# A graph network kernel: mask and maximum moved ahead in a row tile's last step, and two products of one step exchanged

### What is the reference?

```python
def _L0_gnn_ref(x, adj, W1, W2):          # _gc_layer: concat([x, adj @ x]) @ W
    h = relu(_gc_layer(x, adj, W1))
    return relu(_gc_layer(h, adj, W2))

def _L1_gnn_ref(x, S, W, U):              # S: 4096 x 4096, x: 4096 x 256
    S = S + eye(n)
    h = x @ W
    scores = h @ U @ h.T
    mask = S > 0
    att = softmax(where(mask, scores, -inf), axis=-1) * mask
    return (S * att) @ h

x = layernorm(x + _L0_gnn_ref(x, adj, W1, W2))
x = layernorm(x + _L1_gnn_ref(x, adj, W, U))
```

### Which lines change?

In VectorE's step, the remainder of a turned chunk becomes a function of its own. In steps 7 and 15 it is called after the mask, the maximum and the negated maximum; in all others it stays first. The row sums (steps 0 and 8) and the additions to the rows (steps 7 and 15) move behind the mask and the bias of the next chunk. In TensorE's step, the bounced product stands ahead of the turned one, which matters where a step has both. The code behind the loop (`late`) is not changed.

```diff
@@ VectorE @@
-            def turning(k, s):
+            def turned_low(k, s):
                 if of_pe(s, 9) and live(k, s, 9):
                     dve.wait_ge(turned_hi, nth_turn(k, s, 9) + 1)
                     low(turned[:, LO, :], turnP[:, :], turned[:, HI, :].bitcast(F32)).then_inc(turned_lo, 1)
+
+            def turning(k, s):
                 if not of_pe(s, DMA_FLIP) and live(k, s, DMA_FLIP):
...
             def step(k, s):
+                if s % NC < NC - 1:
+                    turned_low(k, s)
                 turning(k, s)
-                if s % NC == 0 and of_tile(k, s, 2):
-                    row_sums(2 * k + s // NC - 2, s // NC)
-                if s % NC == 7 and of_tile(k, s, 2):
-                    n, r = 2 * k + s // NC - 2, s // NC
-                    dve.wait_ge(x1_in[r], 16 * k)
-                    dve.wait_ge(pe_av_done, len(TURNED) * (n + 1))
-                    add_rows(n, r)
                 if live(k, s, 0):
...
+                if s % NC == NC - 1:
+                    turned_low(k, s)
                 if live(k, s, -1):
                     mask_bias(k, s, 1)
+                if s % NC == 0 and of_tile(k, s, 2):
+                    row_sums(2 * k + s // NC - 2, s // NC)
+                if s % NC == 7 and of_tile(k, s, 2):
+                    n, r = 2 * k + s // NC - 2, s // NC
+                    dve.wait_ge(x1_in[r], 16 * k)
+                    dve.wait_ge(pe_av_done, len(TURNED) * (n + 1))
+                    add_rows(n, r)
@@ TensorE @@
+                if not of_pe(s, DMA_AV) and live(k, s, DMA_AV):
+                    a = (s - DMA_AV) % BODY
+                    pe.wait_ge(flipped_lo, nth_bounce(k, s, DMA_AV) + 1)
+                    values(accP[a // NC], a % NC, flip[:, nth_bounce(0, s, DMA_AV) % 2, :, :]).then_inc(dma_av_done, 1)
                 if of_pe(s, PE_AV) and live(k, s, PE_AV):
...
                     values(accP[a // NC], c, turned).then_inc(pe_av_done, 1)
-                if not of_pe(s, DMA_AV) and live(k, s, DMA_AV):
-                    a = (s - DMA_AV) % BODY
-                    pe.wait_ge(flipped_lo, nth_bounce(k, s, DMA_AV) + 1)
-                    values(accP[a // NC], a % NC, flip[:, nth_bounce(0, s, DMA_AV) % 2, :, :]).then_inc(dma_av_done, 1)
```

### What did one profiled run look like?

How to read it: one execution, slowest core, us unless ns; L and a number is a source line. 1 busy time by engine, 2 the same in 40 slices (tenths; PEclk the granted TensorE clock), 3 DMA queues, 4 the chain that set the end, 5 groups by cost and what they waited for, 6 DMA issues and landing times. The chain is left out here.

```text
span 1657.8 us, 28491 instructions
## 1 busy us (share of the span) xinstructions
PE 1624.9 (98%) x8164; PEld 1360.0 (82%) x8164; DVE 1099.7 (66%) x2483; ACT 732.6 (44%) x1439; POOL 586.5 (35%) x510
## 2 busy tenths in 40 slices
PE   8999999999999999999999999999999999999997
PEld 6888888888888888888878888888888888888876
DVE  5555454554566656665576787887887777887775
ACT  5554444454444444444324344344344344344343
POOL 0000000000000000000037677677777777777773
PEclk9999999999999999999999999999999999999999
DMA  7655555555556665666856666656666656666651
GB/s 291 221 198 188 186 191 179 189 202 189 206 188 222 206 212 179 219 219 212 297 205 198 206 197 198 211 191 198 206 196 200 213 190 199 211 191 199 205 183 53
DMA packets 195520, 333.33 MB, mean 201 GB/s; under 512 B 21520, under 2 KB 117264, under 8 KB 194576
## 3 DMA queue, kind: packets, MB, share of 16 engines
q1 hardware_dynamic: 188704, 317.02, 58.0%
q10 hardware_dynamic: 6768, 15.73, 2.5%
HBM read 272.11 MB, written 60.56 MB: 201 GB/s over the span
## 5 line engine op out<-in xcount | busy, mean ns | idle before, releaser
L436 DVE TENSOR_TENSOR adj_parts<-adj_raw,adj_parts 128x512 fp32r<-128x512 f32 x512 | 349.7, 691 | 315.4 <-ACT adj_parts L297 314.7
L297 ACT ACTIVATE adj_parts<-adj_raw 128x512 fp32r<-128x512 f32 x512 | 320.7, 631 | 392.8 <-PE aggP L574 389.5
L968 POOL TENSOR_TENSOR pm<-pm,adj 128x512 f32<-128x512 f32 x252 | 336.7, 1349 | 89.5 <-ACT pm L1054 80.1
L285 POOL TENSOR_TENSOR rstd<-veps,neg_half 128x1 f32<-128x1 f32 x32 | 18.0, 562 | 816.4 <-DVE veps L524 816.4
L973 POOL TENSOR_TENSOR flip_parts<-flip_raw,flip_parts 128x512 fp32r<-128x512 f32 x155 | 206.7, 1333 | 133.0 <-ACT flip_parts L1060 131.3
L1153 DVE CUSTOM_DVE_ANT_0 pm<-scoreP,bias 128x512 f32<-128x512 f32 x256 | 175.9, 687 | 100.3 <-PE scoreP L1261 92.2
L1054 ACT ACTIVATE pm<-pm,nmax 128x512 f32<-128x512 f32 x256 | 182.3, 713 | 110.5 <-DVE nmax L1162 110.5
L1276 PE MATMUL accP<-node_x,flip_parts 128*128 128x512 f32 x620 | 230.6, 406 | 0.0
L572 PE MATMUL aggP<-adj_parts,node_x 128*128 128x512 f32 x512 | 201.4, 393 | 7.7 <-DVE adj_parts L436 7.7
L1259 PE MATMUL scoreP<-node_h,q 128*128 128x512 f32 x512 | 204.5, 399 | 1.7 <-PEq L69 1.7
L572 PE MATMUL aggP<-adj_parts,node_h 128*128 128x512 f32 x512 | 202.2, 395 | 0.0
(11 more groups left out here) (180 smaller groups left out, 2654.3 us busy)
## 6 DMA issues: line engine op xcount, KB each, us to landing
adj_raw<-adjT SPq DMA_DIRECT2D x256, 512.0 KB, 3.4
adj<-adjN SPq DMA_DIRECT2D x128, 512.0 KB, 3.6
zd<-adj SPq DMA_DIRECT2D x155, 256.0 KB, 2.2
flip_raw<-zd SPq DMA_DIRECT2D x620, 64.0 KB, 2.1
x1T<-src_parts ACTq DMA_DIRECT2D x7, 1024.0 KB, 8.6
node_h<-x1T SPq DMA_DIRECT2D x14, 512.0 KB, 6.3
src_raw<-xT SPq DMA_DIRECT2D x8, 512.0 KB, 4.7
h1T<-outT ACTq DMA_DIRECT2D x8, 512.0 KB, 3.3
```

The costliest lines, as they stand in the source:

```text
L297: return nc.scalar.activation(out, value, ACT.Copy)
L436: return nc.vector.tensor_tensor(out, value, high.bitcast(F32), ALU.subtract)
L968: return nc.gpsimd.tensor_tensor(pm[:, slot(a), :], pm[:, slot(a), :], adj[:, a, :], ALU.mult)
```

### How fast was the old version?

| What | Value |
|---|---|
| Median of 3 runs | 1658.75 us (1658.49 to 1658.97) |
| The profiled execution's own time, its span | 1659.66 us, 1657.8 us |
| TensorE busy, whole span | 1624.9 us (98%) |
| VectorE, ScalarE, GpSimd busy | 66%, 44%, 35% |
| TensorE busy from 1200 to 1400 us | 197.70 of 200 us, granted clock 1.00 |
| VectorE busy from 1200 to 1400 us | 155.30 of 200 us |
| Mask and maximum (L1153), mean | 687 ns, 256 times |
| VectorE's block transpose (L1127), near 1223 us | 0.70 us |

### Faster or slower?

New time over old: 1.0031, so close to no change.

The changed kernel took 1663.64 us (median of 8 runs, 1662.15 to 1664.41) against 1658.62 us before (8 runs, 1657.47 to 1658.97): a ratio of 1.0031, with a 95% interval of 1.002 to 1.0041. It is slower by 5.0 us, and the forecast range ended at 1661.5 us. The profiled span went from 1657.8 to 1662.1 us.

What follows compares the result with a forecast made beforehand. The prediction took TensorE to set the pace in the attention half, busy 197.7 of 200 us. A gain of 1.5 us over 15 pairs against 1.3 to 1.7 us at the end summed to no change: 1658.6 us, range 1655.0 to 1661.5.

Steps and rivals of the forecast that it cites:

- The earlier mask: Attention half, step 0 after step 15: negated maximum about 1.4 us sooner; weighted-chunk wait, 0.3 or 0.4 us with handover, goes.
- The remainder of chunk 6: Step 0 after step 15: remainder moves behind transpose and mask; TensorE waits 0.85 us where it lost 0.5 us.
- The two nearly cancel: Per pair of tiles: 0.9 us lost before, 0.85 or less after; gain taken as 0.1 us, 1.5 us over 15 pairs.
- The end of the loop: Loop's end: remainder about 1.7 us later, with the bounced product and work behind it; about 1.3 to 1.7 us paid once.
- the other side: TensorE's waits: shorter handover, nearly all 15 us but the end goes; about 1650 us; chance of over 0.2% faster 0.20.

### Why was the prediction wrong?

The forecast was no change, 1658.6 us and at most 1661.5 us; the changed kernel took 1663.64 us, against 1658.62 us before.

In what follows a body is 16 steps, which go through two row tiles. The remainder is the low part of a chunk that TensorE has turned: VectorE forms it, and TensorE's turned product waits for it. The bounced product is that of a chunk turned by way of the DMA.

**The main cause: the row sums moved out of idle time into a chain that TensorE waits for.** In steps 0 and 8 of a body VectorE reduces and inverts a tile's sums, 0.27 us for the two small operations. Before, that came ahead of the mask, which waits about 2 us for TensorE anyway (it starts 0.04 us after TensorE's turning in step 1 ends, 1230.27 and 1230.23 us). Behind the mask it stands ahead of the remainder of the tile's chunk 0, which had 0.19 us to spare before TensorE's product. The product now starts late and starts slowly, and the steps with it take 3.05 and 3.00 us instead of 2.82 and 2.78 us: 0.45 us in each body of two row tiles. With the row sums alone put back the changed kernel took 1657.41 us, 6.2 us less, and 1.5 us less than the kernel before measured beside it (1658.95 us); with the row sums alone moved the kernel before took 1666.06 us, 7.1 us more. Both runs show the sign and nearly the size: 0.45 us times about 15 bodies is 6.8 us.

**The step that failed.** The prediction summed the remainder, the transpose, the mask and the additions of a tile's last step, and left out what the diff also moves in the first step of the next tile. It took no term for the row sums, and no slack was read for the turned product of chunk 0. The other terms had the right sign, but the gain in each body was sized too small.

- *The earlier mask lets the first weighted chunk of a tile (the first that GpSimd has multiplied by the adjacency, which TensorE turns in step 1) come in time.* Right. The wait of TensorE for it went from 4.9 us in 16 places to 0.7 us in one, and step 1 went from 3.70 to 3.23 us, 0.47 us where 0.4 us was forecast.
- *The remainder of chunk 6, whose product stands in step 0, comes later than the bounced product can hide.* Right: TensorE waited in step 0, which went from 4.90 to 5.10 us, 0.20 us more where 0.35 us was forecast.
- *The two nearly cancel, a gain of 0.1 us in each pair of tiles.* The sign was right and the size was small: with the row sums put back, a body of two tiles took 49.53 us against 49.80 us before, 0.27 us. Over 15 bodies that is 4 us, not 1.5 us.
- *The end of the loop pays 1.3 to 1.7 us once.* Right: the stretch from the last turning in the loop to the first behind it went from 10.54 to 12.15 us. With the row sums put back it stayed at 12.18 us, and with the loop's last remainder put ahead again beside them it was 10.53 us.
- *On the other side stood a gain of about 9 us, to 1650 us, from waits that vanish.* The two waits of 15.4 us less the 2.0 us at the loop's end would be 13.4 us, so by its own figures that side ended near 1645 us. The waits for the remainder didn't vanish, they grew from 10.5 to 15.1 us. With the remainder ahead of the mask in every step, and all else as changed, the kernel took 1653.22 us, so that side would have needed a smaller change.

The account of the difference, worked out from the traces: 0.45 us lost less 0.27 us won is 0.18 us a body (49.80 to 49.99 us in the trace), 2.8 us to the end of the loop (its last turning starts at 1620.02 us before and 1622.79 us after; 0.22 us of it were there at the first score matmul, 842.37 and 842.59 us), and 1.6 us at the end, 4.4 us in all. The profiled spans differ by 4.3 us and the medians by 5.0 us.

The slower time has a second way out: either of two moves undone alone, the row sums' or the remainder's, makes the kernel faster than it was before, and the remainder's gives more back, 10.4 us against 6.2 us. That cost was weighed in the prediction, and the gains of the same change covered it: without the row sums' move all the rest together came out 1.5 us faster than before. The row sums are called the main cause since they turn that gain into the loss, and since their cost stood against no gain: the mask that they made way for in their step waits for TensorE in either order. Both moves undone together weren't run, nor were the move of the additions or the exchange of the two products by itself, so how the gain divides among these isn't shown.

**How the trace had to be read.** A line of waits adds up recorded idle time, and a delay shorter than the modelled overlap of two matmuls leaves none. The row sums alone made the kernel before 7.1 us slower, while the recorded waits for the remainder and for GpSimd grew by 0.5 us. The Trainium skill, in "Perfetto Trace Analysis", section "Tensor Engine Instruction (MATMUL, LD_WEIGHTS)", says that TensorE's end times are computed from the size of the instruction and not observed. The trace agrees: the product of chunk 0 starts 0.16 us later behind the step's first score matmul than before (1.55 and 1.39 us), and no idle time is recorded. The same page of the Trainium skill, in its section "DVE / Act Engine Instruction (TENSOR_ADD, Activation, etc)", says that the other engines see an operation's semaphore update only after its recorded end. The trace agrees: the product starts 0.13 us after the end of the remainder (1232.90 and 1233.03 us).

### What carries over to other kernels?

When an operation of an engine that waits is moved, ask on which side of the wait it lands: ahead of it, it costs nothing while the wait is longer than the operation; behind it, it delays all that comes after. Here 0.27 us of small operations against 0.19 us of slack cost 6 to 7 us over the loop. Look also for what really ends the wait: here it was TensorE's own turning, and the trace named the scores. Read every block that a diff moves, the smallest too, and take the slack of each product of the engine that sets the pace, not only of those that already wait. To find losses that no wait shows, compare the distances between the same instruction in successive steps.

### What did the runs show that was not expected?

- A late product costs more than its delay. The turned product of chunk 0 was 0.16 us late, and its first pair of matmuls then took 0.45 us from start to start where 0.38 us was seen when the operands were ready, or 0.36 us in the kernel with the row sums put back; together these are about the 0.22 us that the step lost.
- Two operations on 8 and on 1 elements per partition took 0.27 us of VectorE's time in the chain, against 0.34 us for the bias, which goes through 512 elements (1230.88 to 1231.22). The Trainium skill, in "VectorE: DVE Perf Modes", section "The TRN2 errata — SBUF-src ops pay a fixed extra latency per instruction", says that VectorE operations that read from SBUF run longer by a fixed cost per instruction, which weighs the more the smaller the operand is. These rows agree: an operation on one element has 0.16 us in the trace, and the bias on 512 elements 0.42 us.
- The first score matmul of the attention half lay between 841.24 and 842.59 us in the six profiles, though the edits change no instruction ahead of it. Why is open. Differences of about 1 us between kernels should not be read as an effect of an edit without the trace.
